# Result rows of an expert layer stored in group order, by one 1 MB transfer in 4 KB runs

### What does this kernel compute?

```python
grouped = x.reshape(b, s // g, g, d)                       # g = 32, d = 1024
logits = jnp.einsum('bntd,des->bntes', grouped, Wc) + bc + tie
perm = (logits == jnp.max(logits, axis=-3, keepdims=True)).astype(x.dtype)
permuted = jnp.einsum('bntd,bntes->bnesd', grouped, perm)
inner = jax.nn.relu(jnp.einsum('bnesd,esdf->bnesf', permuted, W1) + b1)      # ESIZE = 32
result_permuted = jnp.einsum('bnesf,esdf->bnesd', inner, W2) + b2
result = jnp.einsum('bnesd,bntes->bntd', result_permuted, perm)
x = _layernorm(x + result, axis=-1)
```

### What does the change do?

Before, half 0 of `inr` holds groups 0 to 31 and half 1 groups 32 to 63, and the scratch has one region for each half: expert rows of 32 groups, 2 KB per row. Two transfers store a piece, one per half. After, half 0 holds the even groups and half 1 the odd ones, by the order in which the relus read `tmp`; the scratch has one region, in which an expert has all its 64 groups in order. In a partition of `rpn` the rows of half 0 and half 1 lie side by side, which are now two neighbouring groups, so one transfer stores a piece in runs of 4 KB. `load_rpe` reads the same 8 KB per partition, with a step of 128 KB from expert to expert instead of 64 KB. Matmuls, evictions, buffers and tokens stay.

```diff
--- before.py
+++ after.py
@@ -790,9 +790,11 @@
                     free[r] = v
                     relus = []
                     for b in range(4):
+
                         dst = bass.AP(inr.tensor, inr.offset + 32 * b * inr.ap[0][0] + r * 2048 + b * 32,
-                                      [[inr.ap[0][0], 32], [128, 16], [1, 32]])
-                        src = tmp[b * 32: b * 32 + 32, r * 512: r * 512 + 512].rearrange("p (a g) -> p a g", g=32)
+                                      [[inr.ap[0][0], 32], [256, 8], [128, 2], [1, 32]])
+                        src = bass.AP(tmp.tensor, tmp.offset + 32 * b * tmp.ap[0][0] + r * 512,
+                                      [[tmp.ap[0][0], 32], [64, 8], [1, 2], [2, 32]])
                         if b < 3:
                             relus.append(P.act(lambda e, dst=dst, src=src: e.activation(
                                 out=dst, in_=src, func=AF.Relu), [zero[r], v], cost=0.63))
@@ -867,12 +869,11 @@
                 inr_free[s] = t
 
             def store():
-                for half in range(2):
-                    rps_tok[(s, rr)] = P.dma(
-                        "sync", bass.AP(drp.tensor, drp.offset + (half * 4096 + rr * 256) * 1024,
-                                        [[1024, 128], [128 * 1024, 2], [1, 1024]]),
-                        view(rpn[k], half * 1024, (2048, 2), (1, 1024)),
-                        f"d_rps{k}", scat_done.get(s - 1, []) + evs)
+                rps_tok[(s, rr)] = P.dma(
+                    "sync", bass.AP(drp.tensor, drp.offset + 8 * rr * 65536,
+                                    [[2048, 128], [4 * 65536, 2], [1, 2048]]),
+                    rpn[k].rearrange("p (a d) -> p a d", a=2),
+                    f"d_rps{k}", scat_done.get(s - 1, []) + evs, size=1048576)
                 rpn_free[k] = rps_tok[(s, rr)]
                 if rr == 15:
                     for tt in range(4 if s < LAST else 10):
@@ -889,7 +890,7 @@
 
     def load_rpe(s, tt):
         i = rpe_place(s, tt)
-        src = bass.AP(drp.tensor, drp.offset + (tt // 8 * 4096 + tt % 8 * 4) * 1024, [[32768, 128], [1, 4096]])
+        src = bass.AP(drp.tensor, drp.offset + tt * 4096, [[65536, 128], [1, 4096]])
         rpe_tok[(s, tt)] = P.dma("sync", rpl[i], src, f"d_rpe{i}",
                                  all_stored(s) + [rpe_free[i]] + u_free[s], size=1048576)
 
```

### What does the profiler show before the change?

The page is one execution under the profiler, slowest core; times in us unless marked ns, Lnnn a source line. Parts: engine busy times, 40 slices in busy tenths (PEclk is TensorE's granted clock), DMA queues, the critical chain, the costliest instruction groups (busy, mean ns, idle before and its releaser), DMA issues.

```text
span 1831.2 us, 36386 instructions; the slowest of 8 cores (1809.7 to 1831.2 us)
## 1 busy us (share of the span) xinstructions
PE 1562.0 (85%) x15296; PEld 830.7 (45%) x15296; DVE 1142.5 (62%) x2300; ACT 988.0 (54%) x1417; POOL 522.9 (29%) x907
## 2 busy tenths in 40 slices
PE   4699999989988989889997998989997999777633
PEld 2355666534644545434553644533553556323200
DVE  1456544687654665887654574788555566777745
ACT  3445657467765636356774834447674757146500
POOL 1143140302103062721303053540301224730046
PEclk9899999999999999999999999999999999988855
DMA  8999882435557498943737598964556669868997
GB/s 255 194 156 138 147 157 46 119 122 152 197 154 243 163 279 291 286 167 121 221 139 213 180 261 288 273 218 156 148 179 185 221 205 354 281 242 292 342 284 301
DMA packets 120965, 383.18 MB, mean 209 GB/s; under 512 B 10000, under 2 KB 29488, under 8 KB 107616
## 3 DMA queue, kind: packets, MB, share of 16 engines
q1 hardware_dynamic: 84096, 282.10, 47.4%
q0 software_dynamic: 36560, 97.70, 22.7%
q10 hardware_dynamic: 144, 1.05, 0.2%
HBM read 281.19 MB, written 148.90 MB: 235 GB/s over the span
## 4 chain that ended last, share of the span: by engine, by line
PE 63%; DMA 18%; DVE 11%; ACT 4%; POOL 2%; issue 2%; SPq 1%; POOLq 0%; DVEq 0%; ACTq 0%
PE X L520 12%; PE X L417 10%; PE S L492 10%; PE X L595 9%; PE X L735 7%; DMA xTb<-xT 5%; DMA rp_scratch<-rpn 4%; PE X L853 3%; DMA rpe<-rp_scratch 3%; PE S L759 3%; DVE pTn L539 3%; DMA xT<-xT 2%; PE X L442 2%; ACT pr L499 2%; PE X L454 2%
## 5 line engine op out<-in xcount | busy, mean ns | idle before, releaser
L499 ACT ACTIVATE pr<-S 128x1024 bf16<-128x1024 f32 (+2 forms) x640 | 564.1, 903 | 330.7 <-PE S L492 324.3
L520 PE MATMUL X<-vS,pr 128*128 128x129 bf16 x4352 | 363.3, 220 | 24.8 <-DVE pTn L539 23.0
L520 PEld LDWEIGHTS X<-vS,pr 128*128 128x128 bf16 x4352 | 285.8, 98 | 146.3 <-DVE pTn L539 53.2
L492 PE MATMUL S<-qT,kT 128*128 128x512 bf16 (+3 forms) x1280 | 341.7, 348 | 7.9 <-DVE e1tmp L785 5.4
L404 ACT CAST rpn<-X 128x512 bf16<-128x512 f32 x280 | 162.4, 591 | 152.0 <-PE X L853 117.9
L595 PE MATMUL X<-w_o,atT 128*128 128x512 bf16 x992 | 235.2, 385 | 9.6 <-ACT rpn L404 6.9
L417 PE MATMUL X<-xTb,w_q 128*128 128x512 bf16 x864 | 204.5, 383 | 5.9 <-ACT atT L404 1.6
L404 ACT CAST gq<-X 128x512 bf16<-128x512 f32 x270 | 153.5, 589 | 91.1 <-PE X L735 71.3
L405 DVE CAST gq<-X 128x512 bf16<-128x512 f32 x242 | 164.3, 690 | 29.7 <-PE S L759 10.7
L424 DVE SCALAR_TENSOR_TENSOR qT<-X,bq_s,pe_s 128x512 bf16<-128x512 f32 x116 | 86.9, 749 | 119.2 <-PE X L417 119.1
L853 PE MATMUL X<-w2s,inr 128*128 128x512 bf16 x384 | 135.7, 381 | 28.2 <-DVE xw L602 10.6
(11 more groups left out here) (137 smaller groups left out, 1948.2 us busy)
## 6 DMA issues: line engine op xcount, KB each, us to landing
rp_scratch<-rpn SPq DMA_DIRECT2D x128, 512.0 KB, 5.6
rpe<-rp_scratch SPq DMA_DIRECT2D x56, 1024.0 KB, 11.8
xw<-x SPq DMA_DIRECT2D x64, 512.0 KB, 6.2
w1s<-cw SPq DMA_DIRECT2D x32, 1024.0 KB, 5.6
x_scratch<-xw POOLq DMA_DIRECT2D x60, 512.0 KB, 6.9
x2f<-x_scratch SPq DMA_DIRECT2D x52, 512.0 KB, 8.0
y<-x2f POOLq DMA_DIRECT2D x52, 512.0 KB, 8.9
w2s<-cw SPq DMA_DIRECT2D x48, 512.0 KB, 4.7
```

Source lines behind the costliest of these rows:

```text
L492: t = P.pe(lambda e, kc=kc, q0=q0, col=col, w=w, slot=slot: e.matmul(S[sl][:, col: col + w], kT[slot][:, (kc % 4) * 128: (kc % 4) * 128 + ...
L499: ex = P.act(lambda e: e.activation(out=pr[pl][:, 0: width], in_=S[sl][:, 0: width], func=AF.Exp, bias=-CSHIFT, scale=SCALE), [pr_free[pl] ...
L520: t = P.pe(lambda e, kc=kc, q0=q0, col=col, sub=sub, c0=c0, slot=slot: e.matmul(PV[sub // 2][:, c0: c0 + 129], pr[pl][:, col + sub * 128 - ...
```

### How long did it take before?

| | before |
|---|---|
| median of the timed runs | 1847.6 us |
| the profiled execution's own time | 1832.8 us |
| span of the slowest core (of 8: 1809.7 to 1831.2) | 1831.2 us |
| TensorE, VectorE, ScalarE, GpSimd busy | 85%, 62%, 54%, 29% |
| DMA moved by a core | 383.18 MB, mean 209 GB/s |
| queue q1, which all stores and loads of result rows use | 84096 packets, 282.10 MB, 47.4% of 16 engines |
| stores of pieces, `rp_scratch<-rpn` | 128 of 512 KB, median 5.6 us from issue to landing |
| loads of result rows, `rpe<-rp_scratch` (and 8 `rpl`) | 56 of 1 MB, median 11.8 us (35.9) |

### What was predicted before the run?

The last batch was taken as bound by DMA alone, with attention filling the earlier waits: 1847.6 - 2.8 (packets) - 1.5 (fewer waits) + 1.0 (relus), about 1844 us, between 1834 and 1854.

### What happened to the run time?

New time over old: 0.9973, so close to no change.

The changed kernel took 1845.09 us (median), the kernel before 1850.17 us in the runs beside it; the ratio is 0.9973, with a 95% interval of 0.9961 to 0.9985, so about 5 us less. In two later sets of runs the same kernel gave 0.9975 (0.9956 to 0.9993) and 0.9997 (0.9981 to 1.0012).

The account below looks back on a forecast made before the run.

Parts of the forecast that it names:

- The term that was left out: Earlier batches: attention fills the wait (DMA share 0.64), so a cheaper store is worth next to nothing there.
- the fraction of 1.5 us: Last batch's stores and drains of the other batches: fewer waits between a store's end and the next eviction, perhaps 1.5 us.
- The main term: Last batch's store stage: a 4 KB packet saves 5% of two small ones, 2.8 us, all on the path.
- The relus: Relus reading with a two-element step: VectorE's 0.27 us longer, ScalarE's unchanged; one per batch on the path, about 1 us back.
- The strongest way to the other side: Loads of result rows, 128 KB step: served 10% slower, last batch 5 us longer, others about 3, time about 1854 us.

### Why was the prediction right in the number and wrong in the place?

**The main cause.** The change took some 5 us off (ratio 0.9973, 0.9961 to 0.9985, at 1850.17 us before), and about three quarters of that comes from the three batches whose second layer runs interleaved with attention, not from the last one, where DMA is saturated. With the change made in the first three batches alone the ratio was 0.9968 (0.9938 to 0.9998) and the mean of the cores' spans fell from 1822.7 to 1818.0 us; with the change in the last batch alone it was 0.9994 (0.998 to 1.0009) and 1822.1 to 1820.6 us. The standard errors of these two differences, 4.7 and 1.5 us, are 0.8 and 0.7 us.

What was seen to change in the first three batches is how long ScalarE and VectorE stand in front of a result buffer that is still being stored: 14.1 to 17.1 us over these batches, both engines added up, in five kernels with 2 KB packets, 11.1 to 12.4 us in six profiles with 4 KB packets. With the times counted once in which both stand, it is 10.7 to 13.6 us against 7.6 to 8.4 us (10.8 us with a piece in four transfers). These two engines also do the exponentials and masks of attention, and TensorE's attention matmuls need PSUM banks that they empty. In the first batch of the kernel before, the chain that ended last on core 3 runs through such a store and then the projection of attention (L595); the columns are start us, us, what:

```profile
543.13 1.36 SPq L95
544.54 14.63 DMA rp_scratch<-rpn
559.25 1.08 ACT rpn L404 x2
560.38 3.38 PE X L595 x8
```

That the shorter waits are the 4.7 us of the mean is an inference from sizes that agree; no run removed the waits alone, and one speaks against it: with the same 4 KB packets and the waits as short (11.1 us, 7.8 counted once), but a piece in two transfers, the mean fell by only 1.7 us (standard error 0.7), where the changed kernel beside it gained 5.4. The place of the gain is shown, the mechanism is not.

**The term that was left out.** The prediction said that in the earlier batches attention fills the wait, so that a cheaper store is worth next to nothing there. It read that from a DMA share of 0.64 and a TensorE busy 123.6 of 140 us. Both are averages. Only two buffers exist in these batches, and a few stores that land after 13 to 15 us, where the median is 5.4 us, stop the engines two to three times per batch. Changed alone, these batches gave 4.7 us of the mean, whatever part of that the waits are, and not the fraction of 1.5 us that they had been given.

**The main term was mis-sized.** The prediction let a 4 KB packet save 5% of two small ones in the last batch's saturated store stage, 2.8 us. A KB cost the DMA engines 46.4 ns before and 45.0 to 45.5 ns after (46.9 to 48.1 ns in three other kernels with 2 KB packets, 44.4 and 46.2 in two with 4 KB). So the engines saved 2 to 4%, not far from the 5% of the prediction. What failed is the step from there to the time, that all of it is on the path because the engines are saturated: the queue moved 349 GB/s before and 343 to 349 after, and its rate hardly depends on the packet. The way from the end of the first layer to the issue of the last store fell from 67.0 to 66.0 us (66.2 and 65.9 in later profiles), but the loads wait for its landing, and to the landing it was 72.7 us before and 73.0, 73.2 and 73.6 after. The kernel with only this batch changed saved 1.5 us of mean, give or take 0.7, and the interval of its ratio includes 1. The Trainium skill, page "HBM Reference", section "Specifications (TRN2)", gives about 358 GB/s as the share of a core when both cores of a memory domain stream. The 349 GB/s measured here stand close under that, which agrees with a limit that lies behind the packets, but does not show it. No run here had a core stream alone.

**The relus.** The prediction feared that a source step of two f32 elements would cost VectorE its fast rate, 0.27 us for each of its relus. It took 424 ns, against 423 before: no cost. ScalarE's relu, which the prediction left unchanged, went from a median of 630 to 659 ns, 0.03 us for each. By the Trainium skill, page "VectorE: DVE Perf Modes", section "What auto-detection actually checks", the two-port mode of a one-source operation asks for source and destination in SBUF and for outermost dimensions, those of length one left out, that are even or equal, and not for a step of one. The 424 ns agree.

**The strongest way to the other side.** It was that loads with a step of 128 KB from partition to partition, in place of 64 KB, would be served 10% slower and bring the time to about 1854 us (its 5 and 3 us make 1856 us on top of the 1847.6 us before, 1852 on top of the sum of 1844.3). With the kernel before and nothing but these load addresses changed, the ratio was 1.001 (0.9994 to 1.0026) and the mean 1821.8 against 1821.7 us: this did not happen. The danger lay in the other half of the new addresses, which the prediction did not look at: with the rows in group order but stored as before in 2 KB packets, each transfer leaves gaps of 2 KB that the next one fills, and the kernel is slower than before, 1.003 (1.0015 to 1.0045), with 51.5 ns per KB. The new order needs the 4 KB run; packet and order cannot be judged apart.

**What stays open.** With 4 KB packets the mean was 1820.4 us with two transfers for a piece and 1816.7 us with one; the kernel before had 1822.1 beside them. So the merge into one transfer is worth more in this comparison (3.7 us) than the packets (1.7). A higher number of transfers was not seen to cost elsewhere: doubled in the kernel before, it left the mean at 1822.3 against 1822.7 us, and with 4 KB packets and four transfers the loss lay in the last batch, where transfers of 64 partitions left the DMA engines 16% idle. The profiles point behind the interleaved batches: the relus of the last batch started at 1666.0 and 1665.9 us (means over the cores) with two and with four transfers of 4 KB packets, at 1667.3 and 1666.2 in the changed kernel of the same sets and 1667.4 with only the first three batches changed, and at 1668.6 to 1671.9 in four other kernels with 2 KB packets in these batches. But the changed kernel's first profile has 1669.8, against 1668.8 for the kernel before, so this is a hint and no more. Whether a transfer of 1 MB is better than two of 512 KB, and by which wait, no trace here shows.

**Why the number held.** 1844 us were forecast from 1847.6, 3.6 us less, and the ratio means 5.0 us less. The direction was right and the size within a factor of 1.4, but by luck, from terms that partly cancelled: 2.8 us in the last batch where 1.5 us, give or take 0.7, came; 1.0 us of relus that never came; and 4.7 us of mean in batches that had been given almost nothing.

### What carries over to other kernels?

A busy engine in a stage is no proof that its waits are covered: look for the longest landings of a transfer that hands back a buffer from a small ring, not for the median, and count how often the evicting engine stands for it. In the stage where DMA is saturated, 4 KB packets took 2 to 4% off the DMA time of a KB here and left the rate where it was; a store whose pieces interleave in memory lost 11%, so an order of rows and the run length that fills it belong in one change. For effects of a few us on eight cores, compare the mean of the cores' spans as well as the slowest, and change one batch at a time, because two single profiles differ by 2 us in stages where the code is the same. End a stage where the next one is released: a larger last transfer is issued earlier and lands no earlier.

### What did the runs show of the hardware that was not expected?

- Stores of 2 KB runs with gaps of 2 KB between them, filled by the next transfer, took 51.5 ns per KB of DMA time and moved 304 GB/s, against 46.4 ns and 349 GB/s for 2 KB runs that lie side by side in the kernel before (46.9 to 48.1 ns and 338 to 347 GB/s in three others).
- Transfers of 256 KB from 64 partitions with 4 KB packets, queued one behind another, left the DMA share of the store stage at 0.84, and moved 272 GB/s against 343.
- The cores of one profiled execution ended up to 52 us apart (1792.2 to 1843.9 us, with the change in the first three batches alone), with mean granted clocks of 0.955 and 0.940.
- ScalarE's relu of 32x512 elements, f32 to bf16, took 659 ns with a source step of two elements and 630 ns with a step of one; VectorE's took 424 and 423 ns.
